# Attention rows packed into tiles of 128 across heads, in a fused attention and mixture-of-experts kernel

## The edit

The rows of a batch's 16 heads, 1792 of them, are laid end to end and cut into 14 tiles of 128; a pair takes 28 steps instead of 32, and a tile may hold rows of two heads. The queries are stored by batch so that a tile is contiguous. Sums still take quads of 448 columns and projections still go by head; turned rows go into a ring of seven tiles (two quads), and a function finds the steps at which a quad is due after its last tile. The probabilities have 7 buffers of 128 rows instead of 8 of 112. The last step of a pair uses the second score bank. On TensorE the first third of a quad's sums stands behind the transposes, the other two behind the scores of the next two steps; ScalarE copies a quad's sums ahead of the exponential, and does a side job ahead of the scaling. GpSimd splits an expert's weights behind the second context and norm. Positions of side jobs and norms are adapted to 28 steps.

```diff
+TILES_B, STEPS, QUAD = H * N // P, 2 * H * N // P, 4 * N
-        NB = 8
+        NB = 7
...
-        qp = {q: buf("qp_" + q, [P, H, 2 * N], F32R) for q in ("hi", "lo")}
+        qp = {q: buf("qp_" + q, [P, 2, H * N], F32R) for q in ("hi", "lo")}
-        prob = buf("prob", [N, NB, M])
-        pT = {q: buf("pT_" + q, [MP, 2, MC, 4 * N], F32R) for q in ("hi", "lo")}
+        prob = buf("prob", [P, NB, M])
+        pT = {q: buf("pT_" + q, [MP, MC, 2 * QUAD], F32R) for q in ("hi", "lo")}
...
-        JOBS = [(3, "q", 4), (7, "q", 5), (9, "q", 6), (11, "q", 7), (13, "kv", 1), (16, "xT", 0), (19, "q", 0),
-                (23, "q", 1), (27, "q", 2), (29, "kv", 0), (31, "q", 3)]
+        JOBS = [(2, "q", 4), (4, "q", 5), (6, "q", 6), (8, "q", 7), (11, "kv", 1), (14, "xT", 0), (17, "q", 0),
+                (19, "q", 1), (22, "q", 2), (24, "kv", 0), (26, "q", 3)]
...
+        def last_tile(qd):
+            return (QUAD * (qd + 1) - 1) // P
+        def quads_at(p, s, after, first):
+            for qd in range(8):
+                at = last_tile(qd) + after
+                if at == s:
+                    yield p, qd
+                if at - STEPS == s and not first:
+                    yield p - 1, qd
+        def score_bank(s):
+            return S[1 if s == STEPS - 1 else s % 3]
+        def ring_place(s):
+            return slice(s % 7 * P, (s % 7 + 1) * P)
...
                 if XT in jobs:
                     ln_root(p + 1)
-                if XT in jobs and not first:
-                    split_expert(p - 1)
                 split_context(p, 1)
                 if not first:
                     ln2_root(2 * p - 1)
+                if XT in jobs and not first:
+                    split_expert(p - 1)
...
-                need(pe, exp_done, g - 1 if s < 2 else g - 2)
-                three(S[s % 3][0:N, 0:MW], [qp[q][:, h, b * N:(b + 1) * N] for q in ("hi", "lo")],
+                need(pe, exp_done, g - 1 if s in (1, STEPS - 1) else g - 2)
+                rows = slice(j * P, (j + 1) * P)
+                three(score_bank(s)[:, 0:MW], [qp[q][:, b, rows] for q in ("hi", "lo")],
                       [kvT[q][:, b, :] for q in ("hi", "lo")], True, True).then_inc(scores_done, 1)
...
-                    last = nc.tensor.transpose(T[s % 2][0:MP, c * N:(c + 1) * N], prob[:, s % NB, c * MP:(c + 1) * MP],
-                                               ident[0:N, 0:N])
+                    last = nc.tensor.transpose(T[s % 2][0:MP, c * P:(c + 1) * P], prob[:, s % NB, c * MP:(c + 1) * MP],
+                                               ident[:])
...
+            def behind(p, s, jobs, first):
+                for c in (1, 2):
+                    for quad in quads_at(p, s, 5 + c, first):
+                        sums(*quad, c)
+                for k in jobs:
+                    if JOBS[k][0] == s:
+                        side(p, k)
+                if s - 3 < STEPS and (tile := back(p, s - 3, first)):
+                    turn(*tile)
+                for quad in quads_at(p, s, 5, first):
+                    sums(*quad, 0)
+                for j in range(4):
+                    for quad in quads_at(p, s, 9 + j, first):
+                        project(*quad, j)
...
             def body(p, jobs):
                 first = isinstance(p, int) and p == 0
-                for s in range(2 * H):
-                    scores(p, s // H, s % H)
-                    if (s - 1) % 4 < MC and (quad := back(p, (s - 1) // 4 - 2, 8, first)):
-                        sums(*quad, (s - 1) % 4)
-                    for k in jobs:
-                        if JOBS[k][0] == s:
-                            side(p, k)
-                    if head := back(p, s - 3, 2 * H, first):
-                        turn(*head)
-                    if quad := back(p, (s - 1) // 4 - 3, 8, first):
-                        project(*quad, (s - 1) % 4)
+                for s in range(STEPS):
+                    scores(p, s)
+                    behind(p, s, jobs, first)
...
-                for s in range(2 * H):
-                    if head := back(p, s - 4, 2 * H, first):
-                        turned(*head)
+                for s in range(STEPS):
+                    if tile := back(p, s - 4, first):
+                        turned(*tile)
+                    for quad in quads_at(p, s, 7, first):
+                        ctx_sums(*quad)
                     exps(p, s)
-                    if s % 2 == 0 and (head := back(p, s - 1, 2 * H, first)):
-                        norm(*head)
-                    if s % 4 == MC and (quad := back(p, s // 4 - 2, 8, first)):
-                        ctx_sums(*quad)
                     for k in jobs:
                         if JOBS[k][0] == s:
                             side(p, k)
+                    if s % 2 == 0 and (tile := back(p, s - 1, first)):
+                        norm(*tile)
...
-                for s in range(2 * H):
+                for s in range(STEPS):
...
                     maxima(p, s)
-                    if head := back(p, s - 4, 2 * H, first):
-                        turned(*head)
-                    if head := back(p, s - 1, 2 * H, first):
-                        norm(*head)
-                    if s % 4 == MC and (quad := back(p, s // 4 - 2, 8, first)):
+                    if tile := back(p, s - 4, first):
+                        turned(*tile)
+                    if tile := back(p, s - 1, first):
+                        norm(*tile)
+                    for quad in quads_at(p, s, 7, first):
                         ctx_sums(*quad)
```

More of the change, by code:

```diff
@@ L198, in attend @@
         kvT = {q: sb["kvT_" + q] for q in ("hi", "lo")}
-        qp = {q: buf("qp_" + q, [P, H, 2 * N], F32R) for q in ("hi", "lo")}
-        under = nc.sbuf_base - 512
-        prob = buf("prob", [N, NB, M])
-        pT = {q: buf("pT_" + q, [MP, 2, MC, 4 * N], F32R) for q in ("hi", "lo")}
+        qp = {q: buf("qp_" + q, [P, 2, H * N], F32R) for q in ("hi", "lo")}
+        under = nc.sbuf_base - 2048
+        prob = buf("prob", [P, NB, M])
+        pT = {q: buf("pT_" + q, [MP, MC, 2 * QUAD], F32R) for q in ("hi", "lo")}
         zT = {q: buf("zT_" + q, [P, 2, 4 * N], F32R) for q in ("hi", "lo")}
@@ L209, in attend @@
         weights = fuse_weights(nc, io, sb, banks, ctx)
-        nmax = buf("nmax", [N, NB])
-        psum_ = buf("prob_sum", [N, NB])
-        pinv = buf("prob_inv", [N, NB])
+        nmax = buf("nmax", [P, NB])
+        psum_ = buf("prob_sum", [P, NB])
+        pinv = buf("prob_inv", [P, NB])
         stats = buf("stats", [N, 2, 6])
@@ L269, in side_bank, with heads_of, back, units_of @@
             return banks[k - OWN] if isinstance(p, int) and p < 0 else SIDE
+        def heads_of(part, u):
+            return qp[part][:].rearrange("p b (h n) -> p h b n", n=N)[:, 2 * u:2 * u + 2]
         def kv_job(p, b):
             return job_index(p, KV1) if b else job_index(p - 1, KV0)
[L275 to L279, removed]
+        def back(p, s, first):
+            if s >= 0:
+                return p, s
+            return None if first else (p - 1, s + STEPS)
+        def last_tile(qd):
[9 more added lines that the diff above has]
+            return S[1 if s == STEPS - 1 else s % 3]
+        def units_of(t):
+            return [u for u in range(8) if 2 * u * N // P == t]
+        def ring_place(s):
+            return slice(s % 7 * P, (s % 7 + 1) * P)
         LN_P, LN2_P = 5, 7
@@ L286, in second_norm @@
                 for phase, after in (("add", 0), ("aggr", 1), ("roots", 3), ("apply", 6)):
-                    t = H * b + 29 + after
+                    t = STEPS // 2 * b + 26 + after
                     if t == s:
                         yield phase, p, b
-                    if t - 2 * H == s and not first:
+                    if t - STEPS == s and not first:
                         yield phase, p - 1, b
@@ L514, in side, with scores @@
                 last.then_inc(side_done, 1)
[L516 to L522, removed]
+            def scores(p, s):
+                b, j = s // TILES_B, s % TILES_B
+                g = STEPS * p + s
+                if b == 0:
+                    for u in units_of(j):
+                        k = Q[u]
+                        pe.wait_ge(side_lo, job_index(p if k < OWN else p - 1, k) + 1)
+                if j == 0:
                     pe.wait_ge(side_lo, kv_job(p, b) + 1)
-                need(pe, exp_done, g - 1 if s < 2 else g - 2)
-                three(S[s % 3][0:N, 0:MW], [qp[q][:, h, b * N:(b + 1) * N] for q in ("hi", "lo")],
+                need(pe, exp_done, g - 1 if s in (1, STEPS - 1) else g - 2)
+                rows = slice(j * P, (j + 1) * P)
+                three(score_bank(s)[:, 0:MW], [qp[q][:, b, rows] for q in ("hi", "lo")],
                       [kvT[q][:, b, :] for q in ("hi", "lo")], True, True).then_inc(scores_done, 1)
             def turn(p, s):
-                g = 2 * H * p + s
+                g = STEPS * p + s
                 if s % 2:
```

(82 more changed lines are left out.)

## What the kernel has to compute

```python
qh = (q @ Wq).reshape(B, N, 16, 64).transpose(0, 2, 1, 3)      # q = layernorm(x), width 256
kh = (kv @ Wk).reshape(B, M, 16, 64).transpose(0, 2, 1, 3)     # kv = ctx_512, width 128
vh = (kv @ Wv).reshape(B, M, 16, 64).transpose(0, 2, 1, 3)
attn = softmax(einsum('bhnd,bhmd->bhnm', qh, kh) * scale, axis=-1)
out = einsum('bhnm,bhmd->bhnd', attn, vh).transpose(0, 2, 1, 3).reshape(B, N, 1024)
x = x + tanh(g_xattn) * (out @ Wo + bo)
x = x + tanh(g_ffn) * ffn(layernorm(x))                        # router, 14 experts, 2 shared experts
```

## The kernel as it stood

| | |
|---|---|
| time, median of 3 | 1552.91 us (1551.9 to 1553.88) |
| profiled execution's own time | 1553.98 us |
| its span in the profile | 1552.1 us |
| PE (TensorE matmul) busy | 1497.4 us, 96% |
| PEld (weight load, overlaps PE) busy | 1392.5 us, 90% |
| DVE (VectorE) busy | 1139.6 us, 73% |
| ACT (ScalarE) busy | 1010.7 us, 65% |
| POOL (GpSimd) busy | 419.8 us, 27% |

### Profiler output for the unedited kernel

The page is one execution under the profiler, slowest core; times in us unless marked ns, Lnnn a source line. Parts: engine busy times, 40 slices in busy tenths (PEclk is TensorE's granted clock), DMA queues, the critical chain, the costliest instruction groups (busy, mean ns, idle before and its releaser), DMA issues. The chain is left out here.

```text
span 1552.1 us, 34394 instructions
## 1 busy us (share of the span) xinstructions
PE 1497.4 (96%) x10158; PEld 1392.5 (90%) x10158; DVE 1139.6 (73%) x2856; ACT 1010.7 (65%) x2641; POOL 419.8 (27%) x662
## 2 busy tenths in 40 slices
PE   6999999999999999999999999999689989999998
PEld 6899999999999999999999999999479978888888
DVE  5888888888888888878888888888486624444448
ACT  5777777777777777777777777777253334445552
POOL 1013314032241313404033140310100035555530
PEclk9999999999999999999999999999899999999999
DMA  4010321212121130221202111110422146663235
GB/s 117 6 49 15 101 77 46 80 40 101 44 79 69 52 101 14 101 77 46 94 27 101 62 61 74 46 64 10 162 95 109 55 150 232 215 220 130 79 104 226
DMA packets 55295, 136.95 MB, mean 88 GB/s; under 512 B 10480, under 2 KB 38144, under 8 KB 51648
## 3 DMA queue, kind: packets, MB, share of 16 engines
q1 hardware_dynamic: 48608, 118.01, 22.0%
q0 software_dynamic: 6624, 18.13, 3.7%
HBM read 86.69 MB, written 49.43 MB: 88 GB/s over the span
## 5 line engine op out<-in xcount | busy, mean ns | idle before, releaser
L616 ACT ACTIVATE prob<-bank,nmax 112x375 f32<-112x375 f32 x512 | 296.3, 579 | 237.4 <-DVE nmax L705 235.9
L688 DVE TENSOR_TENSOR pT_lo<-bank,pT_hi 125x336 fp32r<-125x336 f32 x512 | 257.0, 502 | 94.8 <-ACT pT_hi L628 92.4
L705 DVE TENSOR_REDUCE nmax<-bank 112x1 f32<-112x375 f32 x512 | 276.4, 540 | 32.4 <-PE bank L484 27.5
L538 PE MATMUL bank<-keep_ident,prob 112*125 112x112 f32 x1536 | 253.4, 273 | 14.6 <-DVE pT_lo L688 14.6
L538 PEld LDWEIGHTS bank<-keep_ident,prob 112*125 112x125 f32 x1536 | 225.7, 188 | 44.0 <-issue 29.7
L628 ACT CAST pT_hi<-bank 125x336 fp32r<-125x336 f32 x512 | 223.6, 437 | 1.3 <-PE bank L538 1.1
L482 PE MATMUL bank<-attend_wvo_hi,zT_hi 128*112 128x256 f32 x512 | 179.2, 350 | 0.6 <-DVE zT_lo L688 0.6
L482 PE MATMUL bank<-attend_kvT_hi,qp_hi 128*112 128x376 f32 x512 | 171.3, 335 | 0.8 <-ACT prob L616 0.7
L484 PE MATMUL bank<-attend_kvT_lo,qp_hi 128*112 128x376 f32 x512 | 171.2, 334 | 0.0
L483 PE MATMUL bank<-attend_kvT_hi,qp_lo 128*112 128x376 f32 x512 | 170.8, 334 | 0.0
L621 ACT ACTIVATE prob<-prob,prob_inv 112x375 f32<-112x375 f32 x256 | 153.2, 598 | 1.6 <-DVE prob_inv L711 0.4
(11 more groups left out here) (245 smaller groups left out, 3802.8 us busy)
## 6 DMA issues: line engine op xcount, KB each, us to landing
w_split<-we_split SPq DMA_DIRECT2D x14, 2048.0 KB, 6.9
keep_weights<-w_split SPq DMA_DIRECT2D x14, 2048.0 KB, 8.3
we_in<-in_w SPq DMA_DIRECT2D x28, 512.0 KB, 6.0
over_y_all<-y_rows SPq DMA_DIRECT2D x14, 512.0 KB, 9.6
kv_in<-in_ctx SPq DMA_DIRECT2D x32, 187.5 KB
h_rows<-hrow SPq DMA_DIRECT2D x32, 112.4 KB, 2.2
over_h_in<-h_rows SPq DMA_DIRECT2D x7, 514.0 KB, 7.0
x_in<-in_x SPq DMA_DIRECT2D x16, 224.0 KB, 2.8
```

Source lines behind the costliest of these rows:

```text
L538: last = nc.tensor.transpose(T[s % 2][0:MP, c * N:(c + 1) * N], prob[:, s % NB, c * MP:(c + 1) * MP], ident[0:N, 0:N])
L616: nc.scalar.activation(prob[:, s % NB, :], S[s % 3][0:N, 0:M], ACT.Exp, bias=nmax[:, s % NB:s % NB + 1], accum_out=psum_[:, s % NB:s % NB ...
L688: return nc.vector.tensor_tensor(dst, src, hi.bitcast(F32), ALU.subtract)
L705: nc.vector.tensor_reduce(nmax[:, s % NB:s % NB + 1], S[s % 3][0:N, 0:M], AX, ALU.max, negate=True).then_inc(max_ready, 1)
```

## Expected

The prediction took TensorE to bound the attention stage: 1553 us, less 33 us for score triples over 16 pairs, plus 3 us of new waits, gave 1523 us, 8 times in 10 between 1510 and 1541.

## On the chip

Faster: a run takes 2.6% less time than it did.

The changed kernel takes 1510.88 us, median of 1510.65 to 1513.62, against 1552.55 us before in the runs beside it: a ratio of 0.9735, with a 95% interval of 0.9718 to 0.9751, 41.7 us less. In the profiled execution the span is 1508.8 us against 1552.1.

What follows compares the result with a forecast made beforehand.

Steps and rivals of the forecast that it cites:

- TensorE sets the pace: Attention stage, 600 to 1000 us: TensorE busy 395.5 of 400 us, against 333.9 for VectorE and 301.0 for ScalarE.
- Score triples at 0.51 us, 2.04 us per pair: TensorE's score matmuls: a step's three still stream 376 columns and last 0.51 us; four fewer save 2.04 us per pair.
- Transposes follow their columns: TensorE's transposes: time follows columns, 128 instead of 112, so 28 wider triples cost what 32 narrow ones did; no saving.
- New waits of 0.2 us per pair: TensorE, from uneven gaps of three and four steps between quads of sums: 0.2 us more per pair, 3 us in all.
- The sum: Whole kernel: 1553 us, less 33 over 16 pairs, plus 3 of waits, makes 1523 us.
- The way to the other side: Four short gaps per pair: sums wait 0.9 us each for VectorE, 3.6 us per pair, giving 1578 us; slower 0.10.

## Looking back

### Why the prediction was right on the time, and where its sum was wrong

**The cause of the gain.** The kernel is 41.7 us faster (1552.55 to 1510.88) because 1792 rows of a batch, cut into 14 tiles of 128 instead of 16 of 112, need 64 triples of score matmuls (three for the scores of a step) and 64 triples of transposes (three for the turning of a tile) fewer on TensorE, which sets the pace of the attention: it was idle for only 10.2 of the 800 us from 200 to 1000 us in the kernel before. Shown: with both kinds issued again in the new tiles and the new order, and with less work for VectorE and ScalarE still, the kernel took 1555.68 us, a ratio of 1.0014 to the kernel before. With the scores alone again it took 1535.49 us, with the transposes alone 1527.43.

**TensorE sets the pace: right.** It stayed so; from 600 to 1000 us it is busy for 390 of 400 us, VectorE for 325.

**Score triples at 0.51 us, 2.04 us per pair: right.** A triple takes 0.515 us in both kernels, as its moving operand kept 376 columns. Putting the 64 back cost 22 to 25 us instead of 33, because two of each pair's four fell into gaps of about 0.3 us that the changed kernel has.

**Transposes follow their columns, so that 28 wide triples cost 32 narrow ones: wrong.** This is the step that failed. A triple takes about 0.32 us with 112 columns and with 128, so four fewer save 1.28 us per pair, 20 us in all; with the 64 transpose triples issued again the kernel took 16.5 us more, 0.25 us for each. With the transposes of the changed kernel cut back to 112 columns the time did not move clear of noise (1511.42 us). The weight load ahead of each transpose is 125 columns wide and lasts 188 ns by the records in either case; that this load sets the pace of the transposes fits the traces, but no run changed its width. The Trainium skill, TensorE: Matmul & The Clock Gate, section Step-by-step: what each phase is for (at LDWEIGHTS), says that a load takes time by its columns and that the number of its rows does not matter; the two traces agree, 188 ns for 112 rows and 187 for 128.

**New waits of 0.2 us per pair: too few.** Idle time of TensorE rose from 0.85 to 1.48 us per pair (10.2 of 800 us at 66.3 us per pair, 18.5 of 800 at 63.7), 0.63 us more, 10 us in all. Most of one pair's idle time is a wait of 1.17 us just behind ScalarE's table load of 1.28 us at the pair's start. The kernel before made this load too, and in the five pairs from 560 to 830 us its transposes showed no wait behind it. With a single load ahead of the loop that wait fell to 0.34 us and the kernel took 1501.35 us. The Trainium skill, ScalarE: Activation LUTs, section What ACT_TABLE_LOAD costs, gives about 1283 ns for a load; the trace agrees with 1.28 us.

**The sum.** Per pair 2.06 for scores and 1.28 for transposes less 0.63 for waits is 2.71 us; the two traces differ by 2.6. The forecast of 1523 us left out the transposes (20 us of gain) and two thirds of the waits (7 us of loss), two errors of opposite sign. Of the 41.7 us gained it named 30, and 1510.88 lies inside the range of 1510 to 1541 by 0.9 us only: that it does is partly luck.

**The way to the other side, sums that wait for VectorE to empty their one bank at the short gaps between quads: a real danger, which the order of ScalarE in the change removes.** In the changed kernel these waits are 1.6 us in all. With the tiles of 128 but ScalarE's and GpSimd's order as before the kernel took 1578.09 us, slower than before, and these waits were 27.4 us, up to 1.2 us each; 1578 us was the time that the prediction had put on this way, but waits for turned rows (34.8 us, 20.0 in the changed kernel) and for the residual sum (10.7 us) were part of it too, so the number agrees partly by chance: the prediction's 0.9 us at 64 short gaps were 58 us on these waits alone. Each part of this order matters alone: with the copy of the sums behind the exponential the kernel took 1527.01 us, with the side job behind the scaling 1527.09, with GpSimd's expert split ahead of the second context 1537.28. The prediction put no price on these reorderings, and so missed that they are what lets the saving through. Their three prices, 16, 16 and 26 us against the changed kernel (14, 13 and 21 by the ratios to the kernel before, timed beside them), make 49 to 58 of the 66 or 67 us; how they add up beyond that was not tried. Nor was TensorE's own new order, the first third of the sums behind the transposes.

### What to carry to other kernels

Full tiles save on the pacing engine the whole time of every instruction that goes away, but price each kind from start to start at both widths: the transposes here did not get longer with a stream of 128 columns instead of 112. When fewer, longer steps replace many, look at the chain that empties a single bank (copy, low part, next sums) and put its copies first in their engine's order: here a copy one exponential later cost 14 to 16 us. After such a change, look once more for what happens once per loop pass: a reload of a table that was set already, behind which the kernel before showed no wait, cost 9.5 us here.

### What the runs showed of the hardware

VectorE's scaling of 128 x 375 from SBUF to SBUF takes 0.42 us, and up to 2.5 us while GpSimd makes its subtractions of 128 x 1024 in the kernel that splits an expert's weights earlier (up to 1.59 us in the changed kernel, 2.05 in the kernel before); beside the same subtractions VectorE's low part of turned rows, which reads PSUM, kept its 0.54 us. The Trainium skill, GPSIMD Engine Reference, section Specifications, says that GpSimd shares its SBUF interfaces with VectorE, with contention for some kinds of VectorE instructions; the trace agrees, with 2.50 against 0.42 us. So moving work of an engine that is busy for 27% of the span changed the time by 21 to 26 us.

TensorE, at a granted clock of 1.00 before, showed 0.54 in the 3.5 us after a wait of 2.23 us in that same kernel, close to the lower of its two levels (1.2 of 2.4 GHz), and 0.98 in the 5 us behind these. Behind a wait of 1.17 us in the changed kernel, by contrast, which ended at 605.01 us, it was 1.00 from 606 to 611 us.
